# The order of the work inside a slot, on VectorE and ScalarE, in a sixteen-wide attention

### What is the reference?

```python
x = x + _L1_attn_ref(_layernorm(x, axis=-1), Wq, bq, Wk, bk, Wv, bv, Wo, bo)
# inside _L1_attn_ref: b, l, d = x.shape (1, 1024, 512); h, hd = 32, 16
q = (x @ Wq.T + bq).reshape(b, l, h, hd).transpose(0, 2, 1, 3)   # k and v alike
scores = jnp.einsum('bhqd,bhkd->bhqk', q, k) / math.sqrt(hd)
scores = jnp.where(causal, scores, -jnp.inf)
att = jax.nn.softmax(scores, axis=-1)
out = jnp.einsum('bhqk,bhkd->bhqd', att, v)
return out.transpose(0, 2, 1, 3).reshape(b, l, d) @ Wo.T + bo
```

### What does the change do?

In both slot loops the pieces that empty spare banks and the two value banks are moved to the head of the slot, before the exponent on ScalarE and before the row maximum on VectorE. Their order among themselves changes too. The parts of q, k and v stay behind the chunk, and no instruction is added or dropped. TensorE's and GpSimd's programs are the same.

```diff
 # ScalarE
                 for n in slots1:
+                    for key in due1["av_out"].get(n, []):
+                        av_out(*key)
+                    for key in due1["o_hi"].get(n, []):
+                        o_hi(*key)
+                    for key in due1["turned"].get(n, []):
+                        turned(*key)
                     if 0 <= n < SLOTS * PAIRS:
                         exponent(n)
                         upper(n)
-                    for key in due1["av_out"].get(n, []):
-                        av_out(*key)
-                    for key in due1["turned"].get(n, []):
-                        turned(*key)
                     for key in due1["parts_hi"].get(n, []):
                         parts(*key)
-                    for key in due1["o_hi"].get(n, []):
-                        o_hi(*key)
 # VectorE
                 for n in slots1:
+                    for key in due1["norm"].get(n, []):
+                        norm(*key)
+                    for key in due1["o_lo"].get(n, []):
+                        o_lo(*key)
+                    for key in due1["add"].get(n, []):
+                        add(*key)
+                    for key in due1["turned_top"].get(n, []):
+                        turned_top(*key)
+                    for key in due1["turned"].get(n, []):
+                        turned(*key)
+                    for key in due1["bias"].get(n, []):
+                        bias(*key)
                     for key in due1["top"].get(n, []):
                         top(*key)
                     for key in due1["score"].get(n, []):
                         maximum(*key)
-                    for key in due1["turned"].get(n, []):
-                        turned(*key)
-                    for key in due1["turned_top"].get(n, []):
-                        turned_top(*key)
-                    for key in due1["norm"].get(n, []):
-                        norm(*key)
                     for key in due1["parts_lo"].get(n, []):
                         parts(*key)
-                    for key in due1["bias"].get(n, []):
-                        bias(*key)
-                    for key in due1["o_lo"].get(n, []):
-                        o_lo(*key)
-                    for key in due1["add"].get(n, []):
-                        add(*key)
```

### What does the profiler show before the change?

How to read it: one execution, slowest core, us unless ns; L and a number is a source line. 1 busy time by engine, 2 the same in 40 slices (tenths; PEclk the granted TensorE clock), 3 DMA queues, 4 the chain that set the end, 5 groups by cost and what they waited for, 6 DMA issues and landing times. The chain is left out here.

```text
span 3340.5 us, 40103 instructions
## 1 busy us (share of the span) xinstructions
PE 2860.0 (86%) x15056; PEld 2307.4 (69%) x15056; DVE 1906.1 (57%) x3235; ACT 1362.3 (41%) x2388; POOL 1215.4 (36%) x646
## 2 busy tenths in 40 slices
PE   7999999998788787878666677899999999999977
PEld 6787778777555555546455455778888877878865
DVE  4544433555666666646435545776666677666662
ACT  3333333332364555562232222454453445445341
POOL 4454445443364555563022032233232323323222
PEclk9999999999898888889778778999999999999998
DMA  3222222222000000002111120000000000000001
GB/s 113 89 99 85 91 90 94 92 91 79 10 20 1 20 1 10 1 1 79 51 39 47 42 73 35 20 29 28 21 20 20 20 20 29 28 21 20 20 26 54
DMA packets 30085, 144.18 MB, mean 43 GB/s; under 512 B 4176, under 2 KB 4560, under 8 KB 29920
## 3 DMA queue, kind: packets, MB, share of 16 engines
q1 hardware_dynamic: 29920, 141.95, 12.5%
HBM read 139.85 MB, written 2.10 MB: 42 GB/s over the span
## 5 line engine op out<-in xcount | busy, mean ns | idle before, releaser
L618 POOL TENSOR_TENSOR w_lo<-raw,w_hi 128x1024 fp32r<-128x1024 f32 (+1 forms) x284 | 565.8, 2004 | 640.3 <-ACT w_hi L773 638.1
L685 POOL TENSOR_TENSOR a_p_lo<-a_prob,a_p_hi 128x1024 fp32r<-128x1024 f32 x144 | 342.5, 2383 | 297.6 <-PE Y L2057 153.9
L773 ACT ACTIVATE w_hi<-raw 128x1024 fp32r<-128x1024 f32 (+1 forms) x268 | 221.2, 843 | 321.9 <-PE Y L418 125.6
L416 PE MATMUL W<-xt_hi,w_hi 128*128 128x512 f32 (+1 forms) x672 | 265.5, 395 | 18.4 <-issue 7.5
L418 PE MATMUL W<-xt_lo,w_hi 128*128 128x512 f32 (+1 forms) x672 | 264.3, 393 | 0.0
L417 PE MATMUL W<-xt_hi,w_lo 128*128 128x512 f32 (+1 forms) x672 | 263.7, 392 | 0.0
L1031 ACT ACTIVATE a_prob<-W,a_nmax 128x256 f32<-128x256 f32 (+7 forms) x256 | 190.1, 742 | 171.8 <-DVE a_nmax L1574 170.7
L921 ACT ACTIVATE a_prob<-W 128x1024 f32<-128x1024 f32 x144 | 147.1, 1022 | 272.3 <-PE W L2018 263.5
L1593 DVE TENSOR_TENSOR a_pt_lo<-Y,a_pt_hi 128x512 fp32r<-128x512 f32 (+3 forms) x384 | 210.6, 552 | 75.9 <-ACT a_pt_hi L1039 73.7
L1039 ACT ACTIVATE a_pt_hi<-Y 128x512 fp32r<-128x512 f32 (+3 forms) x384 | 186.8, 491 | 135.4 <-PE Y L2219 134.0
L1452 DVE TENSOR_REDUCE a_tops<-W 128x2 f32<-128x1024 f32 (+3 forms) x160 | 140.3, 902 | 161.8 <-PE W L2018 160.5
(11 more groups left out here) (311 smaller groups left out, 7407.9 us busy)
## 6 DMA issues: line engine op xcount, KB each, us to landing
raw<-in_weights SPq DMA_DIRECT2D x170, 768.0 KB, 4.1
x<-in_x SPq DMA_DIRECT2D x2, 1024.0 KB, 7.3
out<-x SPq DMA_DIRECT2D x1, 2048.0 KB, 7.4
f_bias<-in_ffn_b SPq DMA_DIRECT2D x6, 256.0 KB
a_bias_qkv<-in_att_qkv_b SPq DMA_DIRECT2D x1, 768.0 KB
f_own_block<-in_own_block SPq DMA_DIRECT2D x2, 256.0 KB
a_bias_o<-in_att_o_b SPq DMA_DIRECT2D x1, 256.0 KB
a_cos<-in_rope_cos SPq DMA_DIRECT2D x1, 256.0 KB
```

Of the source, the lines that this page charges most:

```text
L416: nc.tensor.matmul(o, a_hi, b_hi, start=start, stop=False)
L618: nc.gpsimd.tensor_tensor(w_lo[to][:, lo:hi], raw[:, slot, lo:hi], w_hi[to][:, lo:hi].bitcast(F32), ALU.subtract).then_inc(sem(f"w_lo_{par ...
L685: nc.gpsimd.tensor_tensor(m1.p_lo[n % 2][:, :, :], m1.prob[n % 2][:, :, :], m1.p_hi[n % 3][:, :, :].bitcast(F32), ALU.subtract).then_inc(s ...
L773: nc.scalar.activation(w_hi[slot][:, lo:hi], raw[:, slot, lo:hi], ACT.Sign if sign else ACT.Copy)\
```

### How fast was the old version?

| what | value |
|---|---|
| time, median of 3 runs | 3341.57 us (3340.38 to 3342.08) |
| profiled execution: its own time, and span | 3342.3 us, 3340.5 us |
| busy over the span: TensorE, VectorE, ScalarE, GpSimd | 86%, 57%, 41%, 36% |
| stretch 1254 to 1338 us (inside this layer), busy of 84.00 us: TensorE, VectorE, ScalarE, GpSimd | 65.39, 54.61, 46.26, 44.15 us |
| granted TensorE clock in that stretch, and in 750 to 834 us | 0.88, 0.94 |
| mean of one, 1020 to 1560 us: row maximum (L1452) | 910 ns |
| the same: add of the projected output (L1500) | 682 ns |
| the same: sum of the two halves of an output (L1488) | 1203 ns |
| the same: low half of the probabilities on GpSimd (L685) | 2382 ns |

### What did the forecast say?

The prediction took no engine as full: TensorE busy 65 of 84 us, the rest waiting inside a slot. Its terms, 43 + 12 + 10 - 10 = 55 us saved, gave 3286 us, range 3248 to 3325 us.

### Faster or slower?

Faster: a run takes 3.6% less time than it did.

The changed kernel takes 3221.68 us (3217.22 to 3223.29) against 3340.98 us before: a ratio of 0.9642, with a 95% interval of 0.9625 to 0.9658.

A forecast was written before the change was run, and what follows sets the result against it.

The forecast's parts named there:

- TensorE's waits for a spare bank would mostly go: TensorE's side work in the layer: three quarters of the six largest spare-bank waits, 43 of 57.9 us, would go.
- Half of the smaller waits of that kind: Smaller spare-bank waits of TensorE in the layer, about 23 us: half, 12 us, would go.
- The maximum, now behind the emptying: VectorE's row maximum after the emptying: 10 us added to the 32.0 us TensorE already waits for it.
- Shorter pauses would give back 10 us through the clock: TensorE's granted clock, 0.88 in the stretch against 0.94 before the layer: shorter pauses would lift it, another 10 us back.
- ScalarE's move would be hidden: Exponent on ScalarE 0.6 us later in some slots, hidden by the two slots between exponent and values.
- The way to a slower kernel: Maximum becomes the limit: next scores 0.9 us later in some 100 slots, 90 us lost for 80 saved, about 3352 us; slower 0.07.

### Why was the prediction right in direction and wrong in size?

The main cause of the gain: VectorE no longer waits for the new scores, and the parts of q, k and v no longer stand in front, before it empties the spare bank that TensorE wants back; so TensorE's pauses of 2 us or more in this layer fell from 19 to 4, and with them went most of the half-clock stretches that followed. Taken one after the other, in this sequence, ScalarE's new order gave 15 us (3341.0 to 3325.6), VectorE's emptying ahead of the parts, with the new order of the pieces among themselves, 36 us more (to 3289.8), and emptying ahead of the maximum the last 68 us (to 3221.7). The time went from 3341.0 to 3221.7 us, while 3286 us with a range down to 3248 us had been forecast. In the layer, TensorE lost 73.3 us of idle time and 53.4 us of busy time.

- *TensorE's waits for a spare bank would mostly go, since the emptying fits into VectorE's wait for scores.* Right. The six largest waits of this kind fell from 57.9 to 10.3 us, by 48 us, where 43 had been forecast. With the maximum put back in front of the emptying, the kernel took 3289.8 us, so 68 of the 119 us hang on the order against the maximum.
- *Half of the smaller waits of that kind, 12 of some 23 us, would go.* Too low: of them, 1.3 and 1.1 us are left, so some 21 us went.
- *The maximum, now behind the emptying, would cost TensorE another 10 us.* Wrong. TensorE's waits for the maximum, both forms of it together, were 32.0 + 6.1 = 38.1 us before and 18.5 + 11.0 + 9.6 + 0.4 = 39.5 us after. The place in the slot hardly matters to these waits: with the maximum put back in front of the emptying they were 33.7 + 6.8 = 40.5 us. What makes the maximum late in either order was not tried.
- *Shorter pauses would give back 10 us through the clock, 0.88 against 0.94 elsewhere.* Right in mechanism, and the term that failed most: it was worth 53 us. The 10 us do not come out of the two clocks named: on the 502.7 us that TensorE worked in the layer, 1 - 0.88 / 0.94 is already some 32 us. And the clock rose to 0.96, above the 0.94 before the layer: behind its long pauses TensorE had worked at a clock of 0.50, from 1102 to 1108 us for 6 us in a row, and little of that is left. With 16 pauses put into the changed kernel and nothing else altered, the time rose to 3285.3 us; 35.2 us of that stretch were idle time, and 33.9 us the same matmuls at a lower clock.
- *ScalarE's move would be hidden, as an exponent 0.6 us later costs nothing.* No cost was seen: TensorE's waits for the exponent went from 10.8 to 8.6 us. But the prediction named no gain of its own for this half of the change; the 10.7 us that TensorE waited for ScalarE's copy of q stood among the smaller waits. With ScalarE's order alone changed the kernel took 3325.6 us, a gain of 15 us; with VectorE's alone 3254.3 us, a gain of 87 us. Both give 119 us, 17 more than the two added. Part of that is a chain between the engines: the low half of the output waits for the high half on ScalarE, and with VectorE's order alone TensorE still waited 6.5 + 4.0 us for it, which goes when both move. How the rest of the 17 us divides was not tried.
- *The way to a slower kernel, a maximum late by 0.9 us in some 100 slots,* did not come about, by the same 39.5 us.

The forecast added up idle time (45 us net) and put only a small term beside it for the clock. Measured, the idle time was 73 us, and the clock gave 53 us more. With the measured idle time and only the 10 us for the clock, the time would by this estimate have come out near 3341 - 83 = 3258 us, inside the range; it was the clock term that carried it out.

### What carries over to other kernels?

An engine that both empties TensorE's banks and waits for TensorE's next result should empty first: its wait then falls where nobody needs it. Where TensorE's waits are about to be shortened, look at the granted clock in windows of a few us behind each long pause, and count the slow work behind it together with the pause: here 53 us of longer work stood beside 73 us of idle time, and, where pauses were put into the changed kernel, 34 beside 35. A filler in the wrong place adds work and leaves the pauses: matmuls of zeros, put ahead of the side work in the kernel before, left 16 of the 19 pauses of 2 us or more and the clock at 0.87, and the time rose from 3341.0 to 3404.6 us.

### What did the runs show of the hardware?

That the clock went with the long pauses and not with the idle time was not expected. With ScalarE's order alone changed, 118.1 us of idle time with 16 pauses of 2 us or more went with a clock of 0.89; with pauses put into the changed kernel, 85.2 us with 16 went with 0.88; with the maximum put back first, 97.8 us with only 6 went with 0.92.

The length of one pause does not settle it either. In the changed kernel, where no pause of the stretch reaches 3 us, the clock falls behind all four of 2 us or more (to a mean of 0.50 to 0.70 over the next 3 us or so), but also behind some shorter ones. Near 1057 us TensorE paused 1.45 and 2.08 us with 0.63 us of work between, and from 1060 to 1066 us it worked without a break at a clock of 0.50. Two pauses of 1.82 us, both for the row maximum, both with a clock of 1.00 ahead of them and the same sequence of work behind, ended differently; these are the 3 us right behind each:

```profile
981.83:984.83 3.00, 3.00 (x33) 1.00 0.00 0
1118.04:1121.04 3.00, 3.00 (x20) 0.50 0.00 0
```

Only TensorE's busy time stands before the clock here. So the count of long pauses goes with the clock of the layer in these kernels, but the length of one does not tell what follows it; what else decides was not tried.

The order on VectorE also decides which of its operations run beside GpSimd's 2.4 us ones. The sum of the two halves of an output, 0.29 us when nothing stands in its way, takes 1273 ns on the mean in the layer before and 1843 ns after. At 1056.91 us in the changed kernel it took 2.16 us and ended at 1059.1, with GpSimd's operation of 1056.58 to 1058.9 us beside it; the add behind it came late, and this is the 2.08 us pause named above. So a part of the 8.8 us that TensorE still waits for adds is of this kind.
